# Row attention on one core: P V in f32 on 32 by 32 tiles with results in token order, X transposed back, and a new order of the work

### What does this kernel compute?

```python
def _gn(v, G=32, eps=1e-05):      # 32 groups of 4 channels, over the whole image
    g = v.reshape(B_, H_, W_, G, C_ // G)
    m = jnp.mean(g, axis=(1, 2, 4), keepdims=True)
    s = jnp.var(g, axis=(1, 2, 4), keepdims=True)
    return ((g - m) / jnp.sqrt(s + eps)).reshape(v.shape)

def _L0_conv_ref(x, wq, bq, wk, bk, wv, bv):
    q = jnp.einsum('bhwc,cf->bhwf', x, wq) + bq
    k = jnp.einsum('bhwc,cf->bhwf', x, wk) + bk
    v = jnp.einsum('bhwc,cf->bhwf', x, wv) + bv
    attn = jnp.einsum('bhwc,bhvc->bhwv', k, q)      # within each row of 32 tokens
    attn = jax.nn.softmax(attn, axis=-1)
    out = jnp.einsum('bhwv,bhvc->bhwc', attn, v)
    return out * x

x = x + _L0_conv_ref(_gn(x), wq, bq, wk, bk, wv, bv)
```

### What was edited?

P V becomes 32 f32 matmuls for each image, each on a 32 by 32 tile of TensorE, with the row tiles going to four PSUM banks, which they share with t, the statistics and the scores. The results come in token order. X is transposed back to token order on TensorE and copied by ScalarE; VectorE multiplies the two, and GpSimd adds x. V stays f32, and its bias is added by VectorE on the way out of PSUM. The split of V and of the probabilities, the four placing DMAs, the scaling of the row sums and the small operations for the shift of the output are gone. The group matrix is one matmul in place of eight recorded pieces (four matmuls), and its operand is spread out on GpSimd instead of VectorE. x is loaded and the result stored in pieces of 512 B instead of 4 KB, with 8 instead of 6 buffers for x. Every engine's order is new. The core of the diff:

```diff
 XS = 2.0 ** 9
 WS = 2.0 ** 13
-PS = 2.0 ** 14
-VS = 2.0 ** -21
-OS = XS * WS * VS * PS
...
+def by_quarter(part):
+    return part.rearrange("p (k q w) -> p q k w", q=QUADS, w=ROW)
+def in_tiles(image, h):
+    return image.rearrange("p (q k w) -> p q k w", q=QUADS, w=ROW)[:, :, h * HT:(h + 1) * HT]
...
-    x_v = x.rearrange("b h (q j) c -> b (h q) (j c)", j=TILES)
-    out_v = out.rearrange("b h (q j) c -> b (h q) (j c)", j=TILES)
+    x_v = x.rearrange("b (i j) w c -> b (j w) i c", j=QUADS)
+    out_v = out.rearrange("b (i j) w c -> b (j w) i c", j=QUADS)
...
-        V_hi = sb("V_hi", [P, VB, TILES, C], F16)
-        V_lo = sb("V_lo", [P, VB, TILES, C], F16)
+        V = sb("V", [P, VB, TILES, C])
...
-        prob_pair = sb("prob_pair", [P, SB, TILES, ROW, 2], F16)
-        packed = sb("packed", [P, PC, TILES, ROW], U32)
-        probT = sb("probT", [P, PB, TILES, P], U32)
-        u = sb("u", [P, UB, TOKENS])
-        resT = sb("resT", [P, UB, TOKENS])
+        probT = sb("probT", [P, PB, TILES, ROW])
+        X_tok = sb("X_tok", [P, GB, TILES, C])
+        gated = sb("gated", [P, RB, TILES, C])
...
-        to_ps = [ps(f"to_ps{n}", [P, 512]) for n in range(2)]
         vr_ps = [ps(f"vr_ps{n}", [P, 512]) for n in range(2)]
-        stat_ps = ps("stat_ps", [P, 512])
-        s_ps = ps("s_ps", [P, 512])
+        banks = ps("banks", [P, QUADS, 512])
+        t_ps = [banks[:, n] for n in range(2)]
+        stat_ps, s_ps = banks[:, 2, 0:256], banks[:, 3, 0:256]
+        o_ps = banks[:, :, 256:512]
...
-                    sp.dma_start(probT[part, n % PB, :, q * ROW:(q + 1) * ROW],
-                                 packed[part, n % PC]).then_inc(PT_placed[n % PB], 16)
+                wait_halves(sp, xT_ready, done(n - TK))
+                wait_halves(sp, res_ready, done(n - TK))
+                sp.dma_start(x_tok[:, n % TK], x_v[n]).then_inc(x_loaded[n % TK], 16)
...
             def store(n):
-                sp.wait_ge(res_ready, done(n, 2))
-                sp.dma_start(out_v[n], res[:, n % RB].rearrange("p j c -> p (j c)")).then_inc(stored[n % RB], 16)
+                wait_halves(sp, res_ready, done(n))
+                sp.dma_start(out_v[n], res[:, n % RB]).then_inc(stored[n % RB], 16)
...
+            def spread_out(n):
+                pool.wait_ge(bn_done, 2 * done(n))
+                wait(pool, stat_ready, done(n - XB))
+                nc.gpsimd.tensor_tensor(
+                    spread[:, n % XB],
+                    records[:, n % XB].rearrange("p (o k) -> p o k", o=1).broadcast_to([P, GC, STATS]),
+                    member[:].rearrange("p (j o) -> p j o", o=1).broadcast_to([P, GC, STATS]),
+                    ALU.mult).then_inc(spread_done, 1)
...
-            def result(n, h):
-                nc.gpsimd.tensor_scalar(by_row[:, rows],
-                                        u[:, n % UB, half(h)].rearrange("p (h j q) -> p h j q", j=TILES, h=ROWS // 2),
-                                        o_scale[:], mean_var[:, n % XB, 0:1], ALU.mult,
-                                        ALU.add).then_inc(resT_ready, 1)
...
+            def x_low(n, h):
+                pool.wait_ge(Xhi_ready[h], done(n))
+                wait(pool, vps_ready[h], done(n - HB))
+                nc.gpsimd.tensor_tensor(by_quarter(X_lo[:, n % HB, half(h)]), in_tiles(X[:, n % XB], h),
+                                        by_quarter(X_hi[:, n % HB, half(h)]), ALU.subtract).then_inc(Xlo_ready[h], 1)
+            def add_x(n, h):
+                pool.wait_ge(gated_ready[h], done(n))
+                wait(pool, stored[n % RB], n // RB * 16)
+                nc.gpsimd.tensor_tensor(res[:, n % RB, tiles(h)], gated[:, n % RB, tiles(h)], x_tok[:, n % TK, tiles(h)],
+                                        ALU.add).then_inc(res_ready[h], 1)
...
+            for i in range(3, 31):
+                x_low(i, 0)
+                spread_out(i + 1)
+                x_low(i, 1)
+                probabilities(i - 2)
+                rstd(i + 1)
+                shift(i + 1)
+                add_x(i - 3, 1)
+                add_x(i - 3, 0)
...
-                tiles_in = xT_ps[:].rearrange("p (j h q) -> p j h q", j=TILES, h=ROWS)
-                tiles_out = X[:, n % XB].rearrange("p (h j q) -> p j h q", h=ROWS, j=TILES)
-                nc.scalar.activation(tiles_out, tiles_in, ACT.Identity, bias=x_shift[:, col],
+                wait(act, s_ready, done(n - XB))
+                wait_halves(act, back_ready, done(n - XB))
+                nc.scalar.activation(X[:, n % XB], xT_ps[:], ACT.Identity, bias=x_shift[:, col],
...
+            def x_back(n, h):
+                act.wait_ge(back_ready[h], done(n))
+                wait(act, gated_ready[h], done(n - GB))
+                nc.scalar.copy(X_tok[:, n % GB, tiles(h)].rearrange("p j c -> p (j c)"),
+                               vr_ps[h][:]).then_inc(Xtok_ready[h], 1)
...
+            for i in range(1, 31):
+                x_out(i + 1)
                 x_high(i + 1, 0)
-                result_out(i - 5, 1)
                 x_high(i + 1, 1)
-                v_high(i, 0)
-                p_high(i - 1)
-                v_high(i, 1)
-                x_out(i + 2)
+                x_back(i - 1, 0)
+                t_out(i + 1, 0)
                 exponent(i)
-                t_out(i + 1, 0)
-                result_out(i - 4, 0)
+                t_out(i + 1, 1)
+                x_back(i - 1, 1)
...
                 pe.wait_ge(spread_done, done(n))
-                wait(pe, meanvar_done, done(n - 1))
-                for q in range(QUADS):
-                    part = slice(q * ROW, (q + 1) * ROW)
-                    mm = nc.tensor.matmul(stat_ps[part, 0:GC * STATS], samegroup[:, part],
-                                          spread[:, n % XB].rearrange("p j k -> p (j k)"),
-                                          start=True, stop=True)
-                mm.then_inc(stat_ready, 1)
+                if 0 < n < 4:
+                    pe.wait_ge(meanvar_done, done(n - 1))
+                nc.tensor.matmul(stat_ps[:, 0:GC * STATS], samegroup[:], spread[:, n % XB].rearrange("p j k -> p (j k)"),
+                                 start=True, stop=True).then_inc(stat_ready, 1)
...
+                for h in range(2):
+                    pe.wait_ge(t_ready[h], done(n))
+                if n == 1:
+                    pe.wait_ge(centred_done, done(n - 1))
+                elif n > 1:
+                    pe.wait_ge(gated_ready[0], done(n - 2))
+                    pe.wait_ge(gated_ready[1], done(n - 2))
                 for k in range(TILES):
                     for q in range(QUADS):
-                        row = slice((k * QUADS + q) * ROW, (k * QUADS + q + 1) * ROW)
                         mm = nc.tensor.matmul(s_ps[q * ROW:(q + 1) * ROW, k * ROW:(k + 1) * ROW],
-                                              t[:, n % TB, row], X[:, n % XB, row], start=True, stop=True)
+                                              t[:, n % TB, (k * QUADS + q) * ROW:(k * QUADS + q + 1) * ROW],
+                                              X[:, n % XB, (q * TILES + k) * ROW:(q * TILES + k + 1) * ROW],
+                                              start=True, stop=True)
...
-            def o_product(n, h):
-                if placed_by_dma(n):
-                    pe.wait_ge(PT_placed[n % PB], QUADS * 16 * (n // PB + 1))
-                else:
-                    pe.wait_ge(PT_ready, done(n))
-                pe.wait_ge(Vlo_ready, done(n, 2, h))
-                if real(n + 3):
-                    pe.wait_ge(t_ready, done(n + 3, 2, h))
-                else:
-                    pe.wait_ge(u_ready, done(n - 1, 2, h))
-                pairs = probT[:, n % PB].bitcast(F16).rearrange("p n (w e) -> p n w e", e=2)
-                for k in range(HT):
-                    tile = h * HT + k
-                    to = to_ps[h][:, k * P:(k + 1) * P]
-                    nc.tensor.matmul(to, V_hi[:, n % VB, tile, :], pairs[:, tile, :, 0], start=True, stop=False)
-                    nc.tensor.matmul(to, V_hi[:, n % VB, tile, :], pairs[:, tile, :, 1], start=False, stop=False)
-                    mm = nc.tensor.matmul(to, V_lo[:, n % VB, tile, :], pairs[:, tile, :, 0], start=False, stop=True)
+            def o_product(n):
+                pe.wait_ge(PT_ready, done(n))
+                for h in range(2):
+                    pe.wait_ge(V_ready[h], done(n))
...
+                if n < 29:
+                    pe.wait_ge(meanvar_done, done(n + 3))
+                    pe.wait_ge(centred_done, done(n + 1))
+                    pe.wait_ge(t_ready[0], done(n + 2))
+                    pe.wait_ge(t_ready[1], done(n + 2))
...
+                for s in range(TILES // QUADS):
+                    for j in range(QUADS):
+                        for q in range(QUADS):
+                            rows, to = slice(q * ROW, (q + 1) * ROW), slice(j * ROW, (j + 1) * ROW)
```

(253 more changed lines are left out.)

300 lines of the change are left out of this document (105 added, 195 removed).

### Where does the old version spend its time?

One profiled execution on the slowest core, in us unless ns is written; L12 is line 12 of the kernel. 1 busy time (PEld: TensorE's weight loads), 2 busy tenths in 40 slices (PEclk: granted clock), 3 DMA queues, 4 the chain that ended last, 5 costly groups with the idle time before them and its releaser, 6 DMA issues.

```text
span 253.4 us, 11506 instructions
## 1 busy us (share of the span) xinstructions
PE 233.6 (92%) x4567; PEld 193.5 (76%) x4567; DVE 207.9 (82%) x473; ACT 204.5 (81%) x355; POOL 215.4 (85%) x364
## 2 busy tenths in 40 slices
PE   8757879999999999999999999989999998999791
PEld 4335657888888888887888888878888887878681
DVE  1737888999897888998899989878998987877880
ACT  2427997899988889888899999878898888898532
POOL 7155887999998999999999999979999997998571
PEclk9799999999999999999999999999999999999999
DMA  3930015334565655455555555555455563333654
GB/s 114 362 135 3 4 23 124 96 96 106 183 189 179 189 164 169 151 184 163 145 186 184 185 186 186 170 160 149 129 174 180 184 187 104 106 109 106 228 211 168
DMA packets 42629, 38.43 MB, mean 152 GB/s; under 512 B 34000, under 2 KB 34384, under 8 KB 42576
## 3 DMA queue, kind: packets, MB, share of 16 engines
q1 hardware_dynamic: 41856, 37.50, 47.0%
q10 hardware_dynamic: 720, 0.20, 0.3%
HBM read 16.97 MB, written 16.78 MB: 133 GB/s over the span
## 4 chain that ended last, share of the span: by engine, by line
PE 80%; DVE 6%; issue 4%; POOL 4%; DMA 2%; SPq 2%; ACT 1%; ACTq 0%; DVEq 0%; POOLq 0%
PE xT_ps L455 11%; PE vr_ps L551 10%; PE s_ps L514 8%; PE to_ps L535 6%; PE to_ps L481 6%; PE to_ps L536 5%; PE to_ps L537 5%; PE to_ps L484 5%; PE vr_ps L503 5%; PE vr_ps L501 5%; PE vr_ps L502 5%; PE to_ps L482 5%; PE stat_ps L465 3%; PE vr_ps L427 2%; DMA probT<-packed 2%
## 5 line engine op out<-in xcount | busy, mean ns | idle before, releaser
L277 POOL TENSOR_TENSOR X_lo<-X,X_hi 128x512 f16<-128x512 f32 x64 | 74.1, 1158 | 1.7 <-ACT X_hi L361 1.7
L620 DVE BATCH_NORM_STATS2 records<-xT_ps 128x6 f32<-128x512 f32 x64 | 44.3, 695 | 18.6 <-PE xT_ps L455 16.4
L381 ACT ACTIVATE V_hi<-vr_ps 128x512 f16<-128x512 f32 x64 | 38.9, 607 | 18.7 <-PE vr_ps L503 18.4
L311 POOL TENSOR_SCALAR resT<-u,o_scale,mean_var 128x512 f32<-128x512 f32 x64 | 50.0, 783 | 4.6 <-DVE u L711 1.8
L711 DVE SCALAR_TENSOR_TENSOR u<-to_ps,o_shift,X 128x512 f32<-128x512 f32 x64 | 46.7, 734 | 3.6 <-PE to_ps L537 3.4
L372 ACT ACTIVATE t<-to_ps,h_col,t_scale 128x512 f32<-128x512 f32 x64 | 49.1, 775 | 0.0
L535 PE MATMUL to_ps<-probT,V_hi 128*128 128x128 f16 x256 | 47.1, 220 | 1.9 <-DMA probT<-packed 1.5
L536 PE MATMUL to_ps<-probT,V_hi 128*128 128x128 f16 x256 | 46.6, 218 | 0.0
L537 PE MATMUL to_ps<-probT,V_lo 128*128 128x128 f16 x256 | 46.5, 218 | 0.0
L503 PE MATMUL vr_ps<-w_hi,X_lo 128*128 128x128 f16 x256 | 46.2, 219 | 0.0
L501 PE MATMUL vr_ps<-w_hi,X_hi 128*128 128x128 f16 x256 | 46.1, 219 | 0.0
(11 more groups left out here) (78 smaller groups left out, 485.0 us busy)
## 6 DMA issues: line engine op xcount, KB each, us to landing
x_tok<-in_x SPq DMA_DIRECT2D x32, 512.0 KB, 4.2
out_x<-res SPq DMA_DIRECT2D x32, 512.0 KB, 3.2
probT<-packed SPq DMA_DIRECT2D x120, 32.0 KB, 2.4
w_in<-in_L_conv_wq ACTq DMA_DIRECT2D x1, 64.0 KB, 3.7
w_in<-in_L_conv_wk ACTq DMA_DIRECT2D x1, 64.0 KB, 3.5
w_in<-in_L_conv_wv ACTq DMA_DIRECT2D x1, 64.0 KB, 3.0
b_in<-in_L_conv_bk ACTq DMA_DIRECT2D x1, 0.5 KB, 3.2
b_in<-in_L_conv_bv ACTq DMA_DIRECT2D x1, 0.5 KB, 2.9
```

The costliest lines, as they stand in the source:

```text
L277: nc.gpsimd.tensor_tensor(X_lo[:, n % HB, half(h)], X[:, n % XB, half(h)], X_hi[:, n % HB, half(h)], ALU.subtract).then_inc(Xlo_ready, 1)
L311: nc.gpsimd.tensor_scalar(by_row[:, rows], u[:, n % UB, half(h)].rearrange("p (h j q) -> p h j q", j=TILES, h=ROWS // 2), o_scale[:], mean ...
```

### How fast was the old version?

| what | value |
|---|---|
| profiled execution, own time | 255.09 us |
| its span | 253.4 us |
| PE busy | 233.6 us (92%) |
| PE weight load busy | 193.5 us (76%) |
| DVE busy | 207.9 us (82%) |
| ACT busy | 204.5 us (81%) |
| POOL busy | 215.4 us (85%) |
| chain that ended last | PE 80%, DVE 6%, issue 4%, POOL 4%, DMA 2% |
| DMA | 42,629 packets, 34,000 of them under 512 B; mean 152 GB/s |
| loads of x, stores of the result | 512 KB each, median 4.2 and 3.2 us to landing |
| probT placed by DMA | 120 DMAs of 32 KB, median 2.4 us to landing |

### What was expected?

TensorE, busy for all of a 6.88 us step, was taken to bound the kernel. 254.7 less 13 (31 steps), less 4 (end), plus 2 (in-order waits) gave 239.7 us: predicted 240 us, range 231 to 256 us.

### Faster or slower?

The kernel now needs 5.0% more time.

The kernel after took 266.93 us, the median of 4 runs (265.86 to 269.11), against 254.43 us before (4 runs, 253.18 to 255.62): a ratio of 1.050, 95% interval 1.042 to 1.059. It is slower, where 240 us was forecast.

What follows compares the result with a forecast made beforehand.

Steps and rivals of the forecast that it cites:

- the engine that bounds the kernel: Steady part: TensorE, busy for all of a 6.88 us step, sets its length until POOL or DVE takes over.
- P V 0.95 us: On PE: issue of 64 records, up to 16 tiles together, takes 0.9 us, 0.95 with a change of tiling.
- The side forecast that only four would overlap: On PE: only four row tiles overlap, P V 1.76 us, step 7.2 us, end about 261 us; slower overall had chance 0.14.
- the step 6.4 to 6.5 us: Steady part: the step shortens from 6.88 us to 6.4 to 6.5 us, giving 13 us over 31 steps.
- POOL was forecast at 6.25 us: On POOL, per step: 6.53 us before, less 3.06 removed, plus 2.32 of additions and 0.45 of spreading.
- its additions: On POOL: two new additions per step of about 1.16 us each, priced like X_lo.
- the spreading: On POOL: new spreading work, 0.45 us per step.
- 4 us off the end: After the last row sum: placed and split probabilities and final transposes go, about 4 us less.
- the placing DMA and its wait: Steady part: both go with the change; no separate size was given.
- in-order waits between engines: Whole kernel: waits between engines now nearly level take back some 2 us.

### Why was the forecast wrong?

The main cause of the slower kernel is that TensorE (PE) runs out of instructions while the fetch of its next block waits behind x's own DMAs. Call a gap a stretch of over 0.6 us from the start of one matmul to the start of the next. In the kernel after, the steady part has 15 gaps with 21.5 us in all, against 3 with 3.1 us before. All 15 begin where the count of PE's instructions has the same remainder of 256, the size of a block, and each ends 1.3 to 1.6 us after the end of a packet of the instruction queue. With the loads and stores of the steady part left out, and every compute instruction kept, the gaps were gone, and the kernel took 243.5 us (one execution) instead of 266.9 us.

Two things meet in it:

- PE's stream is denser. P V as 32 f32 matmuls is 64 records and 64 weight loads, in 1.0 us, beside the scores with as many, and by the trace an image takes 362 instructions where it took 294. A block of 256 is used up in 4.7 us, not 6.0. With P V in 16 matmuls of twice the columns, and the bursts as long as ever, the gaps fell to 4.1 us in the one execution that was profiled, the fastest, which took 241.8 us; the median of its four runs was 249.9 us.
- The load of an image and the store of another make one burst of 1 MB in each step. The kernel before had that too, but its burst took 3.1 us, and now it takes 4.4 us (medians). Fetches of instructions that fall into it mostly start near its end: of the 30 between 60 and 225 us, 13 start 0 to 0.7 us before the last packet of a burst. Every fetch that a gap waited for started within a burst or just at its end; none of the ten that started outside led to a gap. Half the burst (load and store apart) left 13.8 us of gaps and 257.2 us; parts of 128 KB spread over the step left 5.7 us and 251.1 us; none at all left 0 us and 243.5 us.

An estimate from these traces shows why the kernel before was spared. From the start of a fetch's packet to the end of the gap that waits for it, 14 of the 15 gaps show 2.2 to 2.7 us. That leaves about 6.0 - 2.4 = 3.6 us before in which a fetch may be late, more than the burst of 3.1 us, and 4.7 - 2.4 = 2.3 us after, less than the burst of 4.4 us. The longest gap by this is some 2.1 us; it was 2.3 us. The estimate is rough, as PE does not use its instructions evenly (P V alone takes 128 in 1.0 us): for bursts of 2.4 us it gives next to no gaps, and the longest measured was 1.4 us.

The Trainium skill, "Runtime: NRT & Kernel Launch", section "Instruction fetch mechanics", says that instructions come in blocks of 16 KiB, 256 of them, on a DMA queue that the sequencer drives itself, and that crossing a block costs a tail bump that is mostly hidden. The trace agrees on the block: 45 packets of 16 KB, and all 15 gaps at the same remainder of 256. It does not agree that the cost is hidden here, with 21.5 us. In these traces PE stopped when it had used 449 counted instructions more than 256 for each fetch that had come before the awaited one. Without x's DMAs the fetches start at 219 to 394 on that count, and nothing stops. So PE seems to hold about two blocks, and a fetch that starts close to 449 comes too late.

The forecast, step by step:

- The forecast took TensorE for the engine that bounds the kernel, so that what leaves it shortens the step. The undisturbed step did go from 6.88 to 6.6 or 6.7 us. But with x's DMAs left out the chain that ended last ran over POOL for 70% of the span and over PE for 8%, with PE busy for 6.6 of 6.66 us: the two were level. And with P V in half as many matmuls, 0.35 us shorter, the step fell by 0.19 us only.
- It gave P V 0.95 us, if up to 16 tiles run together. Its matmuls took 1.0 us, so that they do run together was right. The side forecast that only four would overlap (1.76 us, 261 us) did not happen, though its time lay nearer; that was chance. The Trainium skill, "TensorEngine Tiling (Array Packing)", section "Tiling Modes", has 16 tiles that work independently in this mode; 64 records of 128 columns in 1.0 us, where one alone costs 0.11 us, agree.
- It gave the step 6.4 to 6.5 us. Without any stop it was 6.66 us. P V with the changes of tiling on both sides held PE for 1.09 us in the undisturbed steps and not 0.95. POOL was forecast at 6.25 us and was busy for 6.26 us, in part by luck: its additions took 1.28 us each, not 1.16, and the spreading 0.27 us, not 0.45. The step misses by 0.2 us, some 6 us over the kernel.
- It took 4 us off the end. That was about right: from the last scores to the end it is 14.2 us instead of 17.9 us. The start, not forecast, gave back 2.9 us more, which hides part of the other misses.
- It let the placing DMA and its wait go, and put all in-order waits between engines at 2 us. Here the forecast failed. It counted DMA only as something that the change removes, and the engines as if their instructions were always there. It did not ask how long the bursts of load and store would be, nor count PE's instructions. The steps took 27 us more than undisturbed ones: 233.4 us for 31 steps where 31 of 6.66 us are 206.5 us. The gaps and the three stretches of 3.4 us at half clock, which cost at most 1.7 us each, make up some 26 of them (an estimate).

Not the cause: the pieces of 512 B. With pieces of 4 KB the kernel took 273.9 us, slower still. Left open: why that was slower, and how much of the rest a split of the fetch from x's traffic could give. Not tested either is why the burst grew from 3.1 to 4.4 us. Its first 1.5 us ran at 122 GB/s after the change, with the load issued first, and 352 GB/s before, with the store issued first; with the load first and pieces of 4 KB it was 145 GB/s.

### What carries over to other kernels?

Count an engine's instructions as well as its busy time when a product is cut into many small matmuls: a denser stream needs its blocks sooner, and they come by the same DMA engines as the data. Don't let a large load and a large store go out back to back where one engine uses its instructions fast; issued apart or in parts they cost less here, with the same bytes. A gap with the releaser "issue" in the midst of equal matmuls is the sign to look for, beside a packet of the instruction queue. The proof is to count the engine's instructions up to each gap: gaps that wait for a block all have the same remainder of 256.

### What did the runs show of the hardware?

- An f32 matmul on a 32 by 32 tile of TensorE shows two records, as the f32 matmuls of the scores do, and 64 such records of 128 columns on 16 tiles pass in 1.0 us, 16 ns each.
- Every one of the 54 gaps of over 0.6 us on PE in the steady part of the kernel after and of the runs with load and store apart, with pieces of 4 KB and with four parts began at the same remainder of 256 instructions. In the kernel after they ended 1.3 to 1.6 us after the end of a packet of 16 KB of the instruction queue; the packet itself took 1.0 us (median).
- A stop of 2.2 us on PE was followed, 1.3 us after its end, by 3.4 us at half the clock (at 106.8 us), though PE was busy again all the while; of ten gaps of over 1 us in the steady part, two had this after them, and at a third it began 0.4 us before its end.
- A DMA burst of 1 MB took 4.4 us as 2,048 packets of 512 B and 4.2 us as 256 packets of 4 KB, with the load issued first; 256 packets of 4 KB with the store issued first took 3.1 us (medians).
